# A three-layer state-space model, attention and experts: unrolled passes, small transfers laid into the steps, and the loads of u issued by ScalarE

**Profiler page.** One profiled execution on the slowest core, in us unless ns is written; L12 is line 12 of the kernel. 1 busy time (PEld: TensorE's weight loads), 2 busy tenths in 40 slices (PEclk: granted clock), 3 DMA queues, 4 the chain that ended last, 5 costly groups with the idle time before them and its releaser, 6 DMA issues. The chain is left out here.

```text
span 9518.7 us, 146253 instructions
## 1 busy us (share of the span) xinstructions
PE 6790.7 (71%) x43074; PEld 2754.0 (29%) x43074; DVE 7227.4 (76%) x7063; ACT 5479.8 (58%) x11302; POOL 6176.8 (65%) x4103
## 2 busy tenths in 40 slices
PE   5677767677767776776666777776776577777888
PEld 1222222222222222222222222222222345543333
DVE  6888888888888888888888888888887455555555
ACT  4566666666666666666666666666665344443333
POOL 4788877778877777777778787878886322220000
PEclk7777777777777777777777777778776555567988
DMA  5777777777777777777777777777776333330000
GB/s 168 235 263 250 254 253 243 254 253 252 254 248 251 250 249 252 251 250 251 243 248 253 250 247 253 255 245 257 254 254 213 92 94 93 93 93 14 8 7 7
DMA packets 984053, 1940.52 MB, mean 204 GB/s; under 512 B 588360, under 2 KB 671309, under 8 KB 983197
## 3 DMA queue, kind: packets, MB, share of 16 engines
q1 hardware_dynamic: 983197, 1930.48, 61.9%
HBM read 1459.34 MB, written 438.45 MB: 199 GB/s over the span
## 5 line engine op out<-in xcount | busy, mean ns | idle before, releaser
L700 DVE TENSOR_TENSOR_SCAN h<-ps_d,b_x 128x750 f32<-128x750 f32 (+1 forms) x3584 | 5910.1, 1702 | 1207.4 <-ACT ps_d L607 553.6
L607 ACT ACTIVATE ps_d<-ps_d,decay 128x750 f32<-128x750 f32 (+2 forms) x6144 | 3477.0, 620 | 2418.5 <-PE ps_d L831 2395.0
L737 POOL TENSOR_TENSOR b_x<-b_x,b_in 128x750 f32<-128x750 f32 x2048 | 3294.3, 1647 | 1026.2 <-DMA b_x<-u_rows 841.2
L831 PE MATMUL ps_d<-stack,pick 96*128 96x238 bf16 (+6 forms) x9728 | 2172.4, 337 | 1577.5 <-DVE h L700 1423.4
L740 POOL TENSOR_TENSOR b_x<-b_x,b_in 128x750 f32<-128x750 f32 (+1 forms) x1536 | 2473.8, 1641 | 609.2 <-DMA b_x<-u_rows 607.1
L860 PE MATMUL ps_y<-h,c_out 128*32 128x256 f32 x21504 | 2033.3, 467 | 568.2 <-DVE h L700 347.8
L831 PEld LDWEIGHTS ps_d<-stack,pick 96*128 96x128 bf16 x9728 | 746.9, 105 | 3257.7 <-DVE h L700 2340.6
L625 ACT ACTIVATE y_sb<-ps_y 128x512 f32<-128x512 f32 (+1 forms) x1408 | 825.2, 586 | 214.1 <-PE ps_y L860 205.5
L860 PEld LDWEIGHTS ps_y<-h,c_out 128*32 128x32 f32 x21504 | 507.0, 121 | 1429.4 <-issue 820.0
L1266 POOL TENSOR_TENSOR root<-root,power 96x2 f32<-96x2 f32 x128 | 89.3, 698 | 757.0 <-DVE root L993 757.0
L1607 DVE TENSOR_TENSOR weighted<-ps_m,active 128x375 f32<-128x375 f32 x512 | 258.1, 545 | 310.5 <-ACT active L1489 304.9
(11 more groups left out here) (158 smaller groups left out, 5626.0 us busy)
## 6 DMA issues: line engine op xcount, KB each, us to landing
b_x<-u_rows SPq DMA_DIRECT2D x1536, 750.0 KB, 5.7
y_scratch<-y_sb SPq DMA_DIRECT2D x384, 768.0 KB, 7.1
b_x<-u_rows SPq DMA_DIRECT2D x256, 748.0 KB, 5.8
spread<-rel_sc SPq DMA_DIRECT2D x128, 423.0 KB
y_scratch<-y_sb SPq DMA_DIRECT2D x128, 384.0 KB, 5.7
pos<-spread SPq DMA_DIRECT2D x128, 280.5 KB
stack<-part SPq DMA_DIRECT2D x192, 93.8 KB, 3.4
y_nat<-y_scratch SPq DMA_DIRECT2D x1024, 12.0 KB, 3.2
```

What stands on the lines that cost most here:

```text
L607: last = act.activation(d, d, ACT.Exp, scale=decay[:, stage, e:e + 1])
L700: dve.tensor_tensor_scan(h[:, g % 2, place * wide:(place + 1) * wide], ps_d[:, d_slot(stage, s), 0:wide], b_x[:, slot, half:half + wide], ...
L737: last = pool.tensor_tensor(b_u, b_u, b_in[0][:, 0:n], ALU.mult)
L831: last = pe.matmul(to[:, a:b], pick[:, r, :], stack[stage][:, q, a - j * n:b - j * n], start=True, stop=True)
```

**Timings so far.**

| | before |
|---|---|
| median of three runs | 9520.58 us (9520.3 to 9522.16) |
| profiled execution: its time, its span | 9520.55 us, 9518.7 us |
| busy in the stretch 0 to 7060 us: DVE, POOL, PE, ACT | 5812.95, 5548.35, 4940.05, 4441.87 us |
| same stretch: granted TensorE clock, DMA share | 0.76, 0.75 |
| scans (L700) in the whole kernel | x3584, 5910.1 us busy, 1207.4 us idle before them |
| of that idle time ended by ACT (`ps_d`, L607) | 553.6 us |
| landing of a load of u, median | 5.7 us |

**Computes.**

```python
def _ssm_layer(x, A_log, Dp, W_dbc, W_dt, b_dt):
    A = -jnp.exp(A_log)
    dbc = jnp.einsum('ble,ce->blc', x, W_dbc)
    delta, Bm, Cm = jnp.split(dbc, [DT_RANK, DT_RANK + N_STATE], axis=-1)
    delta = jax.nn.softplus(jnp.einsum('blr,er->ble', delta, W_dt) + b_dt)
    dA = jnp.exp(delta[..., None] * A)
    dBx = (delta * x)[..., None] * Bm[:, :, None, :]
    _, hs = jax.lax.associative_scan(combine, (dA, dBx), axis=1)   # h = h * dA + dBx
    y = jnp.einsum('blen,bln->ble', hs, Cm)
    return y + Dp * x
# x: 64 x 750 x 64; three layers, after the first and the second each two rows in time are averaged (750, 375, 187)
h = _L0_tok_ref(x, ...)
h = h + _L0_attn_ref(_layernorm(h, axis=-1), ...)
h = h + _L0_ffn_ref(_layernorm(h, axis=-1), ...)
```

**Modification.** It does four things. The hardware loop is gone: all passes are written out, with constants in their waits. The eight DMAs that read one group of `y_nat` back were issued in one go; now they are issued in four portions of two, one a step (with lags of 6, 5 and 3 steps for the three layers instead of 6, 6 and 5). The six DMAs that fill `stack` become three of twice the rows, one a step, and the two loads of x and the stores of the hidden rows get a step each. The loads of u are issued by ScalarE, four steps ahead of their use in the plan instead of six, each just ahead of the exponential of a step.

```diff
-U_LEAD = U_STEPS * U_SLOTS - 2
-FETCH_LAG = (6, 6, 5)
+U_LEAD = 4
+FETCH_LAG = (6, 5, 3)
...
-    s += [("ustore", 0), ("stack", 0)]
+    s += [("ustore", 0)] + [("stack", p) for p in range(3)]
+    s += [("xload", b) for b in range(2)] if k == 2 else []
...
-          "last": [("last", 0), ("lastout", 0), ("laststore", 0)]}
+          "last": [("last", 0), ("lastout", 0), ("laststore", 0), ("laststore", 1)]}
...
-         "lastout": 1}
-AFTER = {("low", "rest"): 3, ("low", "b"): 3, ("ustore", "stack"): 2, ("stack", "b"): 1, ("keep", "mean"): 3}
+         "lastout": 1, "stack": 1, "xload": 1}
+AFTER = {("low", "rest"): 3, ("low", "b"): 3, ("stack", "b"): 0, ("xload", "b"): 0, ("laststore", "laststore"): 1, ("keep", "mean"): 3}
...
-                    to_fetch.append([FETCH_LAG[job[0]], ("fetch",) + job[:3]])
-            while to_fetch and to_fetch[0][0] <= 0:
-                plan.append(to_fetch.pop(0)[1])
-            for waiting in to_fetch:
-                waiting[0] -= 1
+                    to_fetch += [[FETCH_LAG[job[0]] + t, ("fetch",) + job[:3] + (t,)] for t in range(4)]
+            plan += [job for wait, job in to_fetch if wait <= 0]
+            to_fetch = [[wait - 1, job] for wait, job in to_fetch if wait > 0]
...
-    STACK_DMAS = 6
+    STACK_DMAS = 3
...
-    def everywhere(eng, iteration):
-
-        for i in range(FIRST_FULL):
-            iteration(i)
-        with eng.Fori(FIRST_FULL, LAST_FULL) as i:
-            iteration(i)
-        for i in range(LAST_FULL, ITERATIONS + 1):
+    def everywhere(iteration):
+
+        for i in range(ITERATIONS + 1):
             iteration(i)
...
-            for p in range(3):
-                for b in range(2):
-                    row = 32 * p + 16 * b
-                    sp.dma_start(stack[kind][row:row + 16, :, :], part[64 * b:64 * b + 64, p, 0:n])\
-                      .then_inc(stacked, 16)
+            sp.dma_start(stack[kind][32 * p:32 * p + 32, :, :], part[:, p, 0:n]).then_inc(stacked, 16)
...
-        def load_u(i, stage, s):
...
-            sp.dma_start(b_x[:, slot, 0:wide], frm).then_inc(u_loaded[slot], 16)
...
+        def load_u(i, stage, s):
+
+            slot = s // U_STEPS % U_SLOTS
+            in_dram = fixed(act, stacks_before(i, "keep2" if stage == 0 else "keep1") * (16 * STORE_DMAS))
+            free = fixed(act, before(i, stage, STEPS) + s - U_STEPS * (U_SLOTS - 1))
+            if s == 0:
+                act.wait_ge(u_stored, in_dram)
+            if due(free):
+                act.wait_ge(scanned, free)
+            wide = U_STEPS * EPS[stage] * LENGTHS[stage]
+            rows = u_rows[stage]
+            frm = bass.AP(tensor=rows.tensor, offset=rows.offset + s * EPS[stage] * LENGTHS[stage],
+                          ap=[[0, E], [E * LENGTHS[stage], 2], [1, wide]])
+            act.dma_start(b_x[:, slot, 0:wide], frm).then_inc(u_loaded[slot], 16)
...
+                elif what[0] == "load":
+                    load_u(i - what[2], what[1], what[3])
```

More of the change, by code:

```diff
@@ L64, in chain @@
     return s
-BY_DMA = ("stack", "ustore", "laststore")
+BY_DMA = ("stack", "ustore", "xload", "laststore")
 CHAINS = {0: chain(0), 1: chain(1), 2: chain(2), "keep1": [("keep", 0)], "keep2": [("keep", 0)],
-          "last": [("last", 0), ("lastout", 0), ("laststore", 0)]}
+          "last": [("last", 0), ("lastout", 0), ("laststore", 0), ("laststore", 1)]}
 DELAY = {"turn": 2, "turned": 1, "mean": 1, "mixed": 1, "z": 2, "zout": 1, "exp": 1, "more": 1, "log": 1, "rest": 1,
          "raised": 1, "logged": 1, "delta": 1, "high": 1, "middle": 3, "b": 2, "bout": 1, "c": 2, "cout": 1, "last": 2,
-         "lastout": 1}
-AFTER = {("low", "rest"): 3, ("low", "b"): 3, ("ustore", "stack"): 2, ("stack", "b"): 1, ("keep", "mean"): 3}
+         "lastout": 1, "stack": 1, "xload": 1}
+AFTER = {("low", "rest"): 3, ("low", "b"): 3, ("stack", "b"): 0, ("xload", "b"): 0, ("laststore", "laststore"): 1, ("keep", "mean"): 3}
 START = (2, 1)
@@ L86 @@
 ITERATIONS = PAIRS + 3
-FIRST_FULL, LAST_FULL = 4, PAIRS - 1
 def partition_of(place):
@@ L395, in _, with load_x, stack_operands @@
             sp.dma_start(dst, src).then_inc(consts_in, 16)
-        def load_x(pair, users=0):
-            frm = [x[pair, b] for b in range(2)]
+        def load_x(pair, b, users=0):
             if due(users):
                 sp.wait_ge(chain_done, users)
-            for b in range(2):
-                sp.dma_start(x_nat[:, :, b, :], frm[b]).then_inc(x_loaded, 16)
-        load_x(0)
-        def stack_operands(i, kind):
+            sp.dma_start(x_nat[:, :, b, :], x[pair, b]).then_inc(x_loaded, 16)
+        for b in range(2):
+            load_x(0, b)
+        def stack_operands(i, kind, p):
             parts = fixed(sp, chained(i, kind, ("reset", 0) if kind else ("low", 1)))
@@ L460, in store_set, with load_y @@
               .then_inc(stored[stage][n % 2], 16)
-        def load_y(i, stage, g):
+        def load_y(i, stage, g, t):
             sets = [(g * SETS[stage] + w) for w in range(SETS[stage])]
@@ L466, in load_y @@
             used = fixed(sp, chain_before(i, "last" if stage == 0 else "keep1"))
-            for n, count in zip(sets, in_dram):
-                sp.wait_ge(stored[stage][n % 2], count)
-            if g == 0:
+            if t == 0:
+                for n, count in zip(sets, in_dram):
+                    sp.wait_ge(stored[stage][n % 2], count)
+            if t == 0 and g == 0:
                 sp.wait_ge(chain_done, used)
@@ L473, in load_y, with store_hidden @@
             frm = scratch[stage][g % 2].rearrange("p c l e -> (p c l e)")
[L474 to L482, removed]
+            for b in range(2):
+                first = (32 * t + 16 * b) * row
+                diagonal = bass.AP(tensor=frm.tensor, offset=frm.offset + first,
+                                   ap=[[row + GE, CH], [CH * GE, SEGS[stage]], [1, GE]])
+                sp.dma_start(y_nat[stage][CH * t:CH * t + CH, :, b, g * GE:(g + 1) * GE], diagonal)\
+                  .then_inc(y_loaded[stage][g % 2], 16)
+        def store_hidden(i, b):
             full = LENGTHS[2] // SEG
@@ L485, in store_hidden @@
             to = hidden[i - 3]
-            parts = [(to[b, 0:full * SEG, :].rearrange("(c q) e -> q c e", q=SEG), to[b, full * SEG:, :])
-                     for b in range(2)]
+            head, rest = to[b, 0:full * SEG, :].rearrange("(c q) e -> q c e", q=SEG), to[b, full * SEG:, :]
             sp.wait_ge(chain_done, chained(i, "last", ("lastout", 0)))
-            for b, (head, rest) in enumerate(parts):
-                sp.dma_start(head, h_out[:, 0:full, 64 * b:64 * b + 64]).then_inc(h_stored, 16)
-                sp.dma_start(rest, h_out[0:tail, full, 64 * b:64 * b + 64]).then_inc(h_stored, 16)
+            sp.dma_start(head, h_out[:, 0:full, 64 * b:64 * b + 64]).then_inc(h_stored, 16)
+            sp.dma_start(rest, h_out[0:tail, full, 64 * b:64 * b + 64]).then_inc(h_stored, 16)
         store_u(-1, 0)
-        stack_operands(-1, 0)
+        for p in range(3):
+            stack_operands(-1, 0, p)
         def iteration(i):
@@ L503, in iteration @@
                 elif what[0] == "fetch":
-                    load_y(i - what[2], what[1], what[3])
-                elif what[0] == "load":
-                    load_u(i - what[2], what[1], what[3])
+                    load_y(i - what[2], what[1], what[3], what[4])
                 elif what[0] == "chain" and what[2][0] == "ustore":
                     store_u(i, what[1])
-                    if what[1] == 2 and runs(i, 0):
-                        load_x(i + 1, chained(i, 2, ("delta", 0)))
+                elif what[0] == "chain" and what[2][0] == "xload":
+                    if runs(i, 0):
+                        load_x(i + 1, what[2][1], chained(i, 2, ("delta", 0)))
                 elif what[0] == "chain" and what[2][0] == "stack":
-                    stack_operands(i, what[1])
+                    stack_operands(i, what[1], what[2][1])
                 elif what[0] == "chain" and what[2][0] == "laststore":
-                    store_hidden(i)
+                    store_hidden(i, what[2][1])
                 if what == ("chain", "keep1", ("keep", 0)) and runs(i, 0) and not runs(i, 2):
-                    load_x(i + 1, chain_before(i, "keep1"))
-        everywhere(sp, iteration)
+                    for b in range(2):
+                        load_x(i + 1, b, chain_before(i, "keep1"))
+        everywhere(iteration)
         sp.wait_ge(h_stored, 64 * PAIRS)
@@ L636, in iteration @@
                     chain_step(i, what[1], what[2])
-        everywhere(act, iteration)
+        everywhere(iteration)
     @block.vector
@@ L708, in iteration @@
                     chain_step(i, what[1], what[2])
-        everywhere(dve, iteration)
+        everywhere(iteration)
     @block.gpsimd
@@ L748, in iteration @@
                     chain_step(i, what[1], what[2])
-        everywhere(pool, iteration)
+        everywhere(iteration)
     @block.tensor
```

(2 more changed lines are left out.)

**Forecast.** VectorE's scans were taken to set the pace in the state-space layers, so its idle time counts. 9520 - 480 (late loads) - 125 (loop's end) + 255 (ScalarE's issue) = 9170 us, range 8960 to 9400 us.

**Effect.** New time over old: 0.9624, so faster.

| | before | after |
|---|---|---|
| median time | 9521.4 us | 9169.6 us (9150.5 to 9172.2) |
| ratio | | 0.9624, 95% interval 0.9607 to 0.9641 |
| profiled execution: span | 9518.7 us | 9165.4 us |
| scans: busy, idle before them | 5910.1, 1207.4 us | 5911.0, 858.9 us |

What follows compares the result with a forecast made beforehand.

Steps and rivals of the forecast that it cites:

- three terms: Changes summed on the 9520 us before: late loads of u -480, the loop's end -125, ScalarE's issue +255 us.
- VectorE's idle time is what counts, and half of it is late loads: State-space layers: VectorE stands still about 1000 us between 1000 and 7000 us, 512 us of it from late loads of u.
- Late loads: 480 us back: Loads of u behind SyncE's bursts: 19.4 us lost a pass, about 15 won back, over 32 pairs 480 us.
- The loop's end: 125 us: Hardware loop's end: VectorE stands 4.83 us behind TensorE's idle; writing out 27 passes saves about 125 us.
- ScalarE pays 0.57 us for each issue, a quarter of it on the path: 255 us: ScalarE issuing 56 loads a pass: 32 us, of which 8 us a pass on the path, adding 255 us.
- The rival, all issues on the path and 9900 us: ScalarE's issue wholly on the path from TensorE to scan: 32 us a pass against 20 won; chance of slower 0.11.

**Why the time was right, and its three terms were not.**

The main cause of the 352 us is that loads of u no longer stand behind other work in SyncE's queue. The scans need a product by GpSimd, GpSimd needs the rows of u, and a load of u can be issued only when its slot has been scanned. Before, SyncE was often in the middle of a burst at that moment: at 3149.89 us, at the start of a pass, it issued sixteen small reads for 8.01 us. The next load went out at 3160.72 us, GpSimd's product waited for it, and VectorE stood 5.87 us for the product, until 3167.46 us:

```profile
3160.72 2.69 SPq L446 DMA_DIRECT2D b_x<-u_rows  x2
3165.66 9.66 POOL L737 TENSOR_TENSOR b_x<-b_x,b_in 128x750 f32<-128x750 f32 x6 [9.35 <-DMA b_x<-u_rows]
```

The 2.8 us between the end of the reads and the load shrink to 0.05 us when the loop is written out, and the gap is as long (5.95 us), so it is the reads that count. The runs show the cause from both sides. Unrolling alone gave 91 us and left gaps of 3.86, 5.95 and 5.05 us near the bursts. From there, spreading SyncE's transfers over the steps with the loads of u still on SyncE gave 273 us more (9159.5 us), and moving only the loads to ScalarE with the bursts kept gave 284 us more (9148.2 us). Either one suffices; both together took 9169.6 and, run again, 9145.5 us. The spreading also halved the number of `stack` transfers and shortened two lags, and the move came with a smaller lead in the plan (four steps for six); these were not tried apart.

That the cost is VectorE's idle time and nothing else is seen in one subtraction, time less VectorE's waits ahead of the scans for ScalarE, GpSimd and issue. Waits and time are of the one profiled execution of each kernel, in us, so the time can differ from the median by some us:

| kernel | waits for ScalarE | for GpSimd | on issue | time | time less waits |
|---|---|---|---|---|---|
| before | 553.6 | 639.3 | 0 | 9520.6 | 8328 |
| unrolled only | 483.8 | 619.0 | 4.2 | 9432.8 | 8326 |
| unrolled, spread, loads on SyncE | 408.7 | 399.0 | 39.3 | 9166.7 | 8320 |
| unrolled, bursts, loads on ScalarE | 586.7 | 229.6 | 4.0 | 9147.6 | 8327 |
| changed (all three) | 551.4 | 277.2 | 16.4 | 9167.2 | 8322 |
| changed, run again | 512.2 | 290.0 | 12.6 | 9138.7 | 8324 |
| changed, issues doubled | 479.5 | 263.4 | 5.0 | 9081.1 | 8333 |
| changed, loop back | 570.5 | 279.1 | 1.3 | 9184.6 | 8334 |

The eight rests lie within 14 us, while the times differ by 439 us.

The prediction point by point:

**VectorE's idle time is what counts, and half of it is late loads.** Right: the idle time ahead of the scans fell by 348.5 us and the span by 353 us.

**Late loads: 480 us back.** The mechanism was right, the size was not: 639 us of waits for GpSimd became 277 us, 362 us less. The step that failed is the share. Of 19.4 us a pass the prediction took 15 as curable, over 32 passes; measured were 362 us over 32, some 11. In the stretch 1000 to 6600 us, of full passes only, the waits fell from 482.4 to 186.1 us. By a pass of 227 us before and about 216 us after (the mean distance of GpSimd's waits for `c_out`), that is from 19.5 to 7.2 us a pass. Of what stayed, the pass looked at has 3.40 us in one gap near its end, behind a load of u that landed late although loads were now on ScalarE's queue, and 1.44 us at its start, where GpSimd waited for ScalarE's `c_out` and not for a load. So not all waits that end with GpSimd are late loads, as the prediction took them to be.

**The loop's end: 125 us.** Too high. Unrolling alone gave 91 us, because of the 4.83 us at a pass's start 1.36 us stay without a loop, as a wait for GpSimd. In the changed kernel putting the loop back costs only 23 us, less than can be told from nothing.

**ScalarE pays 0.57 us for each issue, a quarter of it on the path: 255 us.** The step that failed most. The duration was about right, 0.52 us an issue, but most of it costs the scans nothing, in two ways. ScalarE's timeline after, around one load:

```profile
3006.34 0.86 ACT L580 ACTIVATE ps_d<-ps_d,decay 128x750 f32<-128x750 f32 x1 [0.90 <-PE ps_d L821]
3006.97 0.52 ACTq L596 DMA_DIRECT2D b_x<-u_rows  x1
3007.13 0.85 ACT L580 ACTIVATE ps_d<-ps_d,decay 128x750 f32<-128x750 f32 x1
```

Here the issue begins while one exponential still runs, and the next exponential begins 0.16 us after it and not 0.52 us. It is otherwise where ScalarE stands idle before the issue:

```profile
3055.44 0.86 ACT L580 ACTIVATE ps_d<-ps_d,decay 128x750 f32<-128x750 f32 x1 [0.22 <-PE ps_d L821]
3056.50 0.52 ACTq L596 DMA_DIRECT2D b_x<-u_rows  x1
3057.06 0.86 ACT L580 ACTIVATE ps_d<-ps_d,decay 128x750 f32<-128x750 f32 x1 [0.76 <-PE ps_d L821]
```

The next activation starts 0.56 us after the issue has begun, and so it does, to within 0.02 us, with 235 of the 1452 loads between 1000 and 6600 us. The profile puts these waits down to TensorE, but a distance so even suggests that the issue held ScalarE. The scans did not feel it here; VectorE runs nine of them over this time without a gap:

```profile
3049.91 14.60 DVE L690 TENSOR_TENSOR_SCAN h<-ps_d,b_x 128x750 f32<-128x750 f32 x9
```

How much of it lay on the path is not measured by itself. From the kernels with the loads on SyncE to those with the loads on ScalarE, VectorE's waits for ScalarE rose by 103 us with the bursts kept (484 to 587 us) and by 104 and 143 us with the transfers spread (409 to 512 and 551 us), and late stores, below, may have a part in that. So the runs leave room for some 143 us at most, if a cost of issuing shows as such waits, and not for 255 us. More issuing didn't lengthen the kernel either: with a second small DMA behind each load it took 66 us less (9079.6 against 9145.5 us).

**The rival, all issues on the path and 9900 us,** is refuted by the same rows and the same run.

So 9170 us came out by cancellation, which is luck: -480 for loads was 118 us too much, and -125 + 255 = +130 for what ends with ScalarE was measured as -2 us (553.6 to 551.4 us).

Why ScalarE's waits did not fall by what unrolling saves is shown in part. With the loads of u on ScalarE's own queue, ScalarE stands 120 to 130 us over the whole kernel for stores of `y_sb`, about once a pass, and 39 us where the issues were doubled; with the loads on SyncE it does so for 2.4 us at most. The times from issue to landing of all transfers from and to `y_scratch` go with it, in the kernel before (1000 to 6600 us)

```profile
DMA to landing us min/median/max: 1.5/3.5/10.1
```

and in the changed one:

```profile
DMA to landing us min/median/max: 1.4/4.2/17.0
```

The longest of them takes 9.2 to 10.1 us in the three kernels with the loads on SyncE and 14.5 to 17.0 us in the five with the loads on ScalarE. The store issued at 3205.96 us is waited for by ScalarE until 3220.98 us:

```profile
3220.98 0.60 ACT L613 ACTIVATE y_sb<-ps_y 128x512 f32<-128x512 f32 x1 [5.11 <-DMA y_scratch<-y_sb]
```

The Trainium skill, "DMA: Bandwidth & Descriptors", section "Issuing engines are not separate DMA queues", says that DMAs from ScalarE and SyncE end up on the same 16 DMA engines and interleave, and that issuing from several engines saves only the sequencer's time to issue. With that the trace agrees: bandwidth rose only as the kernel got shorter (248 to 260 GB/s over the state-space stretch), the median landing of a load of u stayed (5.7 and 5.5 us), and transfers on the other queue now land as late as 17.0 us. That the late stores are what offsets the gain is argued, not shown: doubling the issues cut ScalarE's waits for them from 113.4 to 37.6 us and the time by 66 us, but transfers still landed as late as 15.6 us, and it moved other things too.

**What to carry to other kernels.**

When an engine lacks an operand that a DMA brings, look at what the issuing queue was doing at the moment the buffer came free. A burst of small transfers there delays the load by what is left of the burst (8.01 us of reads here, and a gap of 5.87 us), and in this kernel it was enough either to spread the burst or to move the load to another queue. Don't add up the gains of two remedies for the same wait. A DMA issued by a compute engine is to be priced by how late the next instruction starts in its timeline, and by whether the engine behind it then stands, not by the length of the entry in its queue; and one should look at what the transfers of the other queue now wait for.

**What the hardware showed that was not expected.**

- An issue of 0.52 us on ScalarE can overlap the activations before and behind it (next activation 0.16 us after its start). Where ScalarE stood idle, the next activation starts 0.56 us after the issue's start, or within 0.02 us of that, with 235 of 1452 loads. With a second issue right behind the first there are 202 idle times on "issue", 71.7 us in all, where the single issue had none.
- At the loop's end TensorE stands 5.1 us a pass (133.3 us in 26 times), but the loop cost 91 us in 27 passes of the kernel's time, and 23 us, less than can be told from nothing, once the rest was changed.
- 1792 useless small DMAs made the kernel 0.8% faster (0.9524 against 0.9600 of the time before). The cause stays open.
